# Dense update layer of a graph network: where the nodes' own rows join the sum

## The edit

In the update layer the own rows are no longer multiplied with the centring matrix and accumulated in PSUM by TensorE. After the remaining products VectorE adds the loaded rows from SBUF to the sums in PSUM and writes the result to a new SBUF tile of two blocks (`join_rows`); squaring and scaling read that tile. Squares, roots, reduction, inversion and scaling of a node block move one turn later (lag 3 instead of 2), the store one turn later (lag 8 instead of 7), and two of the waits that pace the gathers look five blocks back instead of four. A buffer of loaded rows is now held until the addition has read it, and a PSUM bank is released by the addition instead of by the scaling.

```diff
@@ Nodes.__init__
+            if layer == "update":
+                self.whole = sb(c, "n_whole", [P, 2, ROWS, D])
+                self.joined = sig.get("n_joined")
@@ load
+            if n >= AHEAD and self.layer == "update":
+                sp.wait_ge(self.joined[n - AHEAD], self.joined.done(n - AHEAD))
@@ sum_up
-            if not self.gcn:
+            if self.layer == "update":
+                if n >= 2:
+                    pe.wait_ge(self.joined[n - 2], self.joined.done(n - 2))
+            elif not self.gcn:
                 if n >= 2:
                     pe.wait_ge(self.ready[n - 2], self.ready.done(n - 2))
...
-                    nc.tensor.matmul(to[:, pair(q)], rows_s[:, pair(q)], cen_pair[:, :, 0:D], start=False, stop=False,
-                                     skip_group_check=True)
                     for odd in range(2):
                         last = nc.tensor.matmul(to[:, q * P + odd * D:q * P + odd * D + D], hidden[:, odd, pair(q)], u_w2_cen[:, :],
                                                 start=False, stop=True, skip_group_check=True)
@@
+        def join_rows(self, dve, n):
+            dve.wait_ge(self.summed[n], self.summed.done(n))
+            dve.wait_ge(self.loaded[n], self.loaded.done(n))
+            if n >= 2:
+                dve.wait_ge(self.ready[n - 2], self.ready.done(n - 2))
+            nc.vector.tensor_tensor(self.whole[:, n % 2].rearrange("p (g j) d -> p g j d", g=2), self.sums(n),
+                                    self.rows[:, n % AHEAD].rearrange("p (g j) d -> p g j d", g=2), ALU.add).then_inc(self.joined[n], 1)
+
+        def squares_joined(self, act, n):
+            act.wait_ge(self.joined[n], self.joined.done(n))
...
+            nc.scalar.activation(self.square[:, n % 2], self.whole[:, n % 2], ACT.Square, scale=0.125).then_inc(self.squared[n], 1)
+
+        def scale_joined(self, dve, n):
...
+            nc.vector.tensor_tensor(self.res[:, n % 4], self.whole[:, n % 2], over_width(self.scale[:, n % 2], P, ROWS, D),
+                                    ALU.mult).then_inc(self.ready[n], 1)
@@ second_conv_phase, GpSimd
-                            if t == 1 and n >= 4:
-                                pool.wait_ge(nodes.powered[n - 4], nodes.powered.done(n - 4))
-                            if t == 2 and n >= 4:
-                                pool.wait_ge(nodes.ready[n - 4], nodes.ready.done(n - 4))
+                            if t == 1 and n >= 5:
+                                pool.wait_ge(nodes.powered[n - 5], nodes.powered.done(n - 5))
+                            if t == 2 and n >= 5:
+                                pool.wait_ge(nodes.ready[n - 5], nodes.ready.done(n - 5))
@@ SyncE
-                    over_turns((store_nodes, 7, BLOCKS), (store, 7, BLOCKS), (load, 0, BLOCKS), (load_nodes, 0, BLOCKS),
+                    over_turns((store_nodes, 8, BLOCKS), (store, 7, BLOCKS), (load, 0, BLOCKS), (load_nodes, 0, BLOCKS),
@@ ScalarE
-                    over_turns((squares_nodes, 2, BLOCKS), (squares, 2, BLOCKS), (roots_nodes, 2, BLOCKS), (roots, 2, BLOCKS),
+                    over_turns((squares_nodes, 3, BLOCKS), (squares, 2, BLOCKS), (roots_nodes, 3, BLOCKS), (roots, 2, BLOCKS),
                                (bend_nodes, 1, BLOCKS), (copy_nodes, 0, BLOCKS))
@@ VectorE
-                    over_turns((powers_nodes, 2, BLOCKS), (powers, 2, BLOCKS), (ease, 2, BLOCKS), (invert_nodes, 2, BLOCKS),
-                               (scale_nodes, 2, BLOCKS), (invert, 2, BLOCKS), (mask, 2, BLOCKS), (scale, 2, BLOCKS), (sum_up, 1, BLOCKS))
+                    over_turns((powers_nodes, 3, BLOCKS), (join_nodes, 2, BLOCKS), (powers, 2, BLOCKS), (ease, 2, BLOCKS),
+                               (invert_nodes, 3, BLOCKS), (scale_nodes, 3, BLOCKS), (invert, 2, BLOCKS), (mask, 2, BLOCKS),
+                               (scale, 2, BLOCKS), (sum_up, 1, BLOCKS))
```

More of the change, by code:

```diff
@@ L988, in squares @@
                                  scale=0.125).then_inc(self.squared[n], 1)
+        def join_rows(self, dve, n):
[7 more added lines that the diff above has]
+            act.wait_ge(self.joined[n], self.joined.done(n))
+            if n >= 2:
+                act.wait_ge(self.powered[n - 2], self.powered.done(n - 2))
+            nc.scalar.activation(self.square[:, n % 2], self.whole[:, n % 2], ACT.Square, scale=0.125).then_inc(self.squared[n], 1)
+        def scale_joined(self, dve, n):
+            dve.wait_ge(self.inverted[n], self.inverted.done(n))
+            dve.wait_ge(self.joined[n], self.joined.done(n))
+            if n >= 4:
+                dve.wait_ge(self.stored[n - 4], self.stored.done(n - 4))
+            nc.vector.tensor_tensor(self.res[:, n % 4], self.whole[:, n % 2], over_width(self.scale[:, n % 2], P, ROWS, D),
+                                    ALU.mult).then_inc(self.ready[n], 1)
         def roots(self, act, n):
@@ L1594, in squares_nodes @@
                     def squares_nodes(n):
-                        nodes.squares(act, n)
+                        nodes.squares_joined(act, n)
                     def roots_nodes(n):
                         nodes.roots(act, n)
-                    over_turns((squares_nodes, 2, BLOCKS), (squares, 2, BLOCKS), (roots_nodes, 2, BLOCKS), (roots, 2, BLOCKS),
+                    over_turns((squares_nodes, 3, BLOCKS), (squares, 2, BLOCKS), (roots_nodes, 3, BLOCKS), (roots, 2, BLOCKS),
                                (bend_nodes, 1, BLOCKS), (copy_nodes, 0, BLOCKS))
@@ L1630, in scale, with join_nodes @@
                         norm.scale_rows(dve, n)
+                    def join_nodes(n):
+                        nodes.join_rows(dve, n)
                     def powers_nodes(n):
@@ L1638, in scale_nodes @@
                     def scale_nodes(n):
-                        nodes.scale_rows(dve, n)
-                    over_turns((powers_nodes, 2, BLOCKS), (powers, 2, BLOCKS), (ease, 2, BLOCKS), (invert_nodes, 2, BLOCKS),
-                               (scale_nodes, 2, BLOCKS), (invert, 2, BLOCKS), (mask, 2, BLOCKS), (scale, 2, BLOCKS), (sum_up, 1, BLOCKS))
+                        nodes.scale_joined(dve, n)
+                    over_turns((powers_nodes, 3, BLOCKS), (join_nodes, 2, BLOCKS), (powers, 2, BLOCKS), (ease, 2, BLOCKS),
+                               (invert_nodes, 3, BLOCKS), (scale_nodes, 3, BLOCKS), (invert, 2, BLOCKS), (mask, 2, BLOCKS),
+                               (scale, 2, BLOCKS), (sum_up, 1, BLOCKS))
             sig.end_phase()
```

## The computation

```python
def _layernorm(x, axis=-1, eps=1e-05):
    m = jnp.mean(x, axis=axis, keepdims=True)
    v = jnp.var(x, axis=axis, keepdims=True)
    return (x - m) / jnp.sqrt(v + eps)

def _mlp(x, W1, b1, W2, b2):
    return jax.nn.relu(x @ W1 + b1) @ W2 + b2
...
    aggregated = jax.ops.segment_sum(messages, col, num_segments=nodes.shape[0])
    upd_in = jnp.concatenate([nodes, aggregated], axis=-1)
    return _mlp(upd_in, uW1, ub1, uW2, ub2)
...
    x = _layernorm(x + _L3_gnn_ref(x, src, dst, edge_attr_32, ...), axis=-1)
```

## Baseline

| | us |
|---|---|
| median of 3 runs | 5169.54 (5166.43 to 5170.01) |
| the profiled execution: own time | 5170.97 |
| the profiled execution: span in the trace | 5169.1 |
| mean granted TensorE clock over the span | 0.888 |
| TensorE busy, whole span | 4409.3 (85%) |
| VectorE busy, whole span | 3315.3 (64%) |
| ScalarE busy, whole span | 1901.1 (37%) |
| GpSimd busy, whole span | 2830.7 (55%) |

### Its profile

One profiled execution on the slowest core, in us unless ns is written; L12 is line 12 of the kernel. 1 busy time (PEld: TensorE's weight loads), 2 busy tenths in 40 slices (PEclk: granted clock), 3 DMA queues, 4 the chain that ended last, 5 costly groups with the idle time before them and its releaser, 6 DMA issues. The chain is left out here.

```text
span 5169.1 us, 80284 instructions
## 1 busy us (share of the span) xinstructions
PE 4409.3 (85%) x25341; PEld 3022.9 (58%) x25341; DVE 3315.3 (64%) x6849; ACT 1901.1 (37%) x3531; POOL 2830.7 (55%) x2859
## 2 busy tenths in 40 slices
PE   5989998999989999579987898989898767777765
PEld 1278886888877777246666455555555444444433
DVE  9967776676656666567766688888888633333332
ACT  0056665444434444112121144545454422222222
POOL 0066664776645555576632544444443067777777
PEclk9989999999989999766665998989899688988898
DMA  1089997899956665345433433434343132222221
GB/s 37 1 249 286 287 288 227 221 233 231 230 153 164 166 165 159 85 97 121 115 76 74 98 94 91 100 86 101 93 95 78 34 79 64 65 54 64 65 64 30
DMA packets 1124520, 649.11 MB, mean 126 GB/s; under 512 B 907542, under 2 KB 940589, under 8 KB 1124104
## 3 DMA queue, kind: packets, MB, share of 16 engines
q1 hardware_dynamic: 1036296, 555.84, 39.3%
q0 software_dynamic: 87808, 88.16, 8.7%
HBM read 384.69 MB, written 261.63 MB: 125 GB/s over the span
## 5 line engine op out<-in xcount | busy, mean ns | idle before, releaser
L2183 POOL DMA_INDIRECT r_got<-x_table,slot_idx x392 | 430.3, 1098 | 752.2 <-DVE r_both_t L2407 320.5
L1056 POOL DMA_INDIRECT o_rows<-in_x_dram,dst_idx x392 | 370.6, 945 | 467.6 <-POOLq L347 265.5
L1507 POOL DMA_INDIRECT b_rows<-h_table,slot_idx x392 | 369.5, 943 | 291.1 <-DVE n_power L1012 122.1
L2498 POOL DMA_INDIRECT m_rows<-x_table,slot_idx x392 | 376.1, 959 | 235.7 <-issue 118.8
L1962 POOL DMA_INDIRECT t_got<-x_table,slot_idx x392 | 385.7, 984 | 189.2 <-issue 109.4
L2637 DVE TENSOR_TENSOR_SCAN m_both<-m_keep,m_both,m_rows_t 128x512 f32<-128x512 bf16 x97 | 124.1, 1280 | 562.6 <-PE m_rows_t L2560 562.6
L1318 POOL DMA_INDIRECT a_got<-node_table,src_idx x392 | 375.8, 959 | 194.2 <-DVE a_conv L1454 56.0
L2282 PE MATMUL r_source_t<-r_masked,rel_pair 64*128 64x512 f32 x980 | 468.9, 624 | 0.0
L2284 PE MATMUL r_own_t<-r_masked,rel_pair 64*128 64x512 f32 x980 | 468.8, 624 | 0.0
L2506 POOL DMA_INDIRECT out_dram<-s_res,put_out x392 | 390.6, 996 | 137.2 <-issue 113.1
L1012 DVE TENSOR_REDUCE n_power<-n_square 128x8 f32<-128x512 f32 x294 | 200.5, 682 | 384.4 <-ACT n_square L987 381.2
(11 more groups left out here) (401 smaller groups left out, 12502.6 us busy)
## 6 DMA issues: line engine op xcount, KB each, us to landing
x_table<-n_res SPq DMA_DIRECT2D x196, 256.0 KB
n_rows<-x_table SPq DMA_DIRECT2D x196, 256.0 KB, 3.4
x_table<-s_res SPq DMA_DIRECT2D x294, 128.0 KB
node_table<-n_wide SPq DMA_DIRECT2D x98, 272.0 KB, 4.0
h_table<-n_conv SPq DMA_DIRECT2D x98, 256.0 KB, 3.9
x_table<-s_res SPq DMA_DIRECT2D x98, 256.0 KB
r_feats<-in_edge_attr_dram SPq DMA_DIRECT2D x390, 64.0 KB
n_rows<-in_x_dram SPq DMA_DIRECT2D x97, 256.0 KB, 3.8
```

What stands on the lines that cost most here:

```text
L1056: nc.gpsimd.indirect_dma_start(out=rows[:, n % 4, t, :], out_offset=None, in_=x, in_offset=bass.IndirectOffsetOnAxis(ap=dst_idx[:, n * TIL ...
L1507: nc.gpsimd.indirect_dma_start(out=rows[:, n % 4, t, 0:D], out_offset=None, in_=h_table, in_offset=bass.IndirectOffsetOnAxis(ap=slot_idx[: ...
L2183: nc.gpsimd.indirect_dma_start(out=got[:, n % RING, t, :], out_offset=None, in_=x2_table, in_offset=bass.IndirectOffsetOnAxis(ap=slot_idx[ ...
L2498: nc.gpsimd.indirect_dma_start(out=rows[:, n % 4, t, 0:D], out_offset=None, in_=x3_table, in_offset=bass.IndirectOffsetOnAxis(ap=slot_idx[ ...
```

## A guess before measuring

The prediction took TensorE to bound the stage. From 5169.5 us it subtracted 86 us for the removed products over 98 turns and added 3 us for drain, giving 5087 us, range 5072 to 5125 us.

## Timing with the edit

New time over old: 0.9828, so faster.

| | us |
|---|---|
| changed kernel, median of 4 runs | 5079.44 (5077.56 to 5083.74) |
| kernel before, on the same chip | 5167.99 (5165.22 to 5170.01) |
| ratio, 95% interval | 0.9828 (0.9814 to 0.9843) |
| span of the profiled execution, before and after | 5169.1 and 5081.9 |

The change makes the kernel 88.5 us faster. The first view is the windows of the changed kernel: us of the stretch, then busy us (instructions) of PE, PEld, DVE, ACT, POOL, then granted clock, DMA share and GB/s; it answers to the earlier trace rows.

The account below looks back on a forecast made before the run.

Parts of the forecast that it names:

- TensorE bounds the stage: Stage where the change acts: in 200 us PE is busy 191.25 us at full clock, VectorE 120.75, ScalarE 88.32.
- all of the removed time lies on its path: Node sum on TensorE: removing four centring products shortens a turn by 0.88 us, 86 us over 98 turns.
- a fall of TensorE's clock: Rival: VectorE's chain holds up each turn, TensorE's waits pull its clock below full; 5190 us, chance of slower 0.04.
- The size of a product: Centring products on TensorE: one takes 0.22 us between starts, passes 0.11 us each, four products 0.88 us a turn.
- the addition costs VectorE 0.69 us and no time in the turn: VectorE: one addition of 0.69 us raises its work from 3.92 to about 4.6 us in a 5.62 us turn; fits.
- The order on VectorE: Scan ready about 0.4 us before the edge sum; reduction and addition end near 1804.5, while edge sum and squares run.
- The longer drain: End of the stage: the later norm lengthens the drain by part of a turn, 1 to 3 us.

## Afterwards

### Why the prediction was right

The main cause: TensorE's sum of a node block stands in the ring of work that closes each turn of the loop, and eight passes of the centring products (four float32 products, two passes each) left it. The sum went from 2.74 to 1.84 us, the turn from 6.50 to 5.61 us, 98 times, and the wait of TensorE's weight load for the ReLU stayed at 0.52 us. With the products alone put back into the changed kernel the turn was 6.50 us again and the kernel 0.9991 of the time before; with the products alone left out of the kernel before it took 0.9831, the same as the whole change, 0.9828.

Point by point:

- The prediction said that TensorE bounds the stage and that all of the removed time lies on its path. The second was right. The first was right in its result and not the whole of it. TensorE was busy 191 of 200 us before and 190 after, and idle in each turn for 0.28 us, in front of the node sum. But the turn is closed by a ring: node sum and edge sum on TensorE, squares of the edge sum, their reduction on VectorE, the ReLU on ScalarE, and the next node sum. Two runs made the turn longer with the same work on TensorE in each turn; it only waited longer (busy 172 and 178 of 200 us). They delayed the edge reduction on VectorE by 0.46 us (the norm back in the turn of its sum: 2.30 instead of 1.84 us behind the start of the edge sum) and by 0.27 us (the addition made three times: 2.11 us), and the turn grew by 0.44 and 0.26 us. So the edge norm stands in the ring with next to no slack, and TensorE's busy share does not tell which of its work is on the path. That the transposes, which run beside the ReLU, would give less if they were removed follows from this order; no run shows it.
- The prediction named a fall of TensorE's clock as a way to lose. It did not come: the granted clock was 1.00 (2.4 GHz) before and after, and 1.00 even where TensorE was busy only 172 of 200 us.
- The size of a product, two passes of 0.11 us, read from the starts of neighbouring weight loads in the timeline, held: 0.88 us forecast and 0.89 us measured per turn (6.50 to 5.61 us). Starts were the thing to read. The records of the passes overlap: in the kernel before a weight load of these products is recorded with 194 ns and a matmul with 296 ns (line below), and eight times 296 ns would have been 2.4 us a turn. The Trainium skill, page "TensorE: Matmul & The Clock Gate", section "LDWEIGHTS (loading the stationary operand)", puts a weight load at its number of columns over 1.2, in ns. For 128 columns that is an estimate of 107 ns; the trace has 0.11 us between the starts.

```profile
L950 PE MATMUL n_sum_t<-cen_pair,n_turned_s 128*128 128x128 f32 x748 | 160.3, 296 | 0.0
```

- That the addition costs VectorE 0.69 us and no time in the turn was right. It measured 691 ns, and VectorE went from 3.92 to 4.54 us of work in a turn of 5.61 us (forecast: 4.6 in 5.62). The kernel with no addition at all had the same turn, 5.60 us. The Trainium skill, page "VectorE: DVE Perf Modes", section "The TRN2 errata", gives 691 ns for a float32 two-tensor addition of 512 elements; the trace agrees.
- The order on VectorE was right: first the scan, ready for the edge sum, then the node block's reduction and the addition while the edge sum still runs. The scan ended 0.37 us before the edge sum began (forecast 0.4). Reduction and addition were done before the edge sum's squares, with 0.84 us of idle time behind them. This was no given: with the norm put back into the turn of its sum, with the same products gone and the same addition, addition, square and reduction stood in a row, TensorE's wait rose from 0.52 to 0.97 us, the turn to 6.05 us, and 33 of the 88 us were lost. The addition is free in the order with the norm one turn later, and not in this one; other orders were not run.
- The reserve was small: the idle time had no room for two more additions. With the addition made three times in each turn VectorE was busy 192 of 200 us, the turn was 5.86 us and 22 us were lost.
- The longer drain was forecast at 1 to 3 us and measured at 1.9 us, the distance from the last edge store to the last node store.

The forecast was 5087 us, the time 5079.4 us. Of the 7.6 us between them 1.5 us are the kernel before itself, which took 5168.0 us in these runs and 5169.5 us in those known before. In the profiled executions the stage ended 84.4 us earlier, where 83 us were forecast. The relation stage behind it took 3.3 us less than before. That is not the change's doing: it was also 1340 us long in the run with the products left out of the kernel before and in the run with the norm put back, and 1337 us long in the run with three additions. What makes it one or the other stays open. Nor is the attention stage fixed, which no run changed: 690.0 to 692.2 us in five of the traces and 684.1 us in the one with three additions. The rest, some 1.4 us, is within the spread of the runs. The step itself is best read at the end of its stage, 84.4 us against 83.

### What to carry to other kernels

Where an accumulation into PSUM holds a product that only adds something VectorE already has in SBUF, its price is the spacing of weight-load starts on TensorE. If that product stands in the ring that closes the turn, and VectorE has an idle gap for the addition outside it, the addition pays in full (0.89 us gained each turn for 0.69 us of hidden work). Follow the ring from start to start around one turn; the busy share does not show it. An operation put between a sum and its norm delays whatever stands behind it on its engine: with the norm in the turn of its sum that was the edge reduction, and the order with the norm one turn later was 33 us better, for 2 us of drain.

### What was not expected of the hardware

VectorE's instructions can start closer together than their recorded length. Additions of 128x512 float32 with no wait between them are recorded with about 0.68 us each and start every 0.60 us (three in 1.79 us up to the next instruction). The reserve of an engine, counted in further instructions of this kind, is therefore larger than idle time over mean duration: two more additions used 1.19 us, where the records had suggested 1.4 us. The trace of the kernel before has it too: the scaling starts at 1806.90 us, is recorded with 0.69 us, and VectorE's next instruction starts 0.61 us behind its start.

```profile
1806.90 0.69 DVE L1026 TENSOR_TENSOR n_res<-n_sum_t,n_scale 128x512 f32<-128x512 f32 x1
...
1807.51 0.17 DVE L1237 RECIPROCAL s_scale<-s_deviation 128x4 f32<-128x4 f32 x1
```
